# The first tile whose place comes from a table, moved ahead of the conditional blocks

**Profiler page.** The page is one execution under the profiler, slowest core; times in us unless marked ns, Lnnn a source line. Parts: engine busy times, 40 slices in busy tenths (PEclk is TensorE's granted clock), DMA queues, the critical chain, the costliest instruction groups (busy, mean ns, idle before and its releaser), DMA issues.

```text
span 513.0 us, 8552 instructions
## 1 busy us (share of the span) xinstructions
PE 460.3 (90%) x2153; PEld 349.8 (68%) x2154; DVE 237.1 (46%) x446; ACT 306.4 (60%) x513; POOL 232.6 (45%) x152
## 2 busy tenths in 40 slices
PE   1079997999996799999999999999999999999991
PEld 1054655557675688788888888888888888888740
DVE  6999999896975221252212212222122221222257
ACT  1597999884524266476574665756657557466510
POOL 1100000756762690691780880385484078633252
PEclk9999999997989799999999999999999999999996
DMA  8719400405567563164254353146146223764469
GB/s 285 289 69 380 167 0 2 166 2 215 201 230 242 182 217 140 51 220 144 71 195 144 107 180 123 62 145 223 53 144 214 62 74 112 209 178 140 128 235 338
DMA packets 32835, 81.31 MB, mean 158 GB/s; under 512 B 3825, under 2 KB 3825, under 8 KB 32817
## 3 DMA queue, kind: packets, MB, share of 16 engines
q0 software_dynamic: 11888, 42.88, 24.4%
q1 hardware_dynamic: 20352, 37.17, 21.5%
q10 hardware_dynamic: 576, 1.05, 0.5%
HBM read 51.81 MB, written 29.28 MB: 158 GB/s over the span
## 4 chain that ended last, share of the span: by engine, by line
PE 72%; DVE 16%; DMA 6%; issue 2%; ACT 1%; SPq 1%; POOLq 1%; POOL 0%; DVEq 0%; ACTq 0%
PE ps L1350 56%; PE ps L1283 6%; PE ps L1340 3%; PE ps L1382 3%; PE ps L1310 2%; DMA rows<-grouped 2%; DVE stats L872 2%; DVE xn L841 1%; DMA x<-in_x_dram 1%; DVE xn L843 1%; DVE cmaxp L819 1%; DMA first_slot<-results,yrow_i 1%; DMA grouped<-zero 1%; DVE x L891 1%; DVE x L1212 1%
## 5 line engine op out<-in xcount | busy, mean ns | idle before, releaser
L1350 PE MATMUL ps<-wsplit,rT 128*128 (+1 forms) x864 | 213.0, 402 | 3.3 <-issue 2.8
L1350 PEld LDWEIGHTS ps<-wsplit,rT 128*128 128x128 f32 x864 | 161.4, 190 | 40.1 <-issue 3.4
L1350 PE MATMUL ps<-wsplit,hT 128*128 (+1 forms) x432 | 110.8, 406 | 2.2 <-DVE hT L967 1.6
L439 POOL TENSOR_TENSOR wsplit<-wraw,wsplit 128x2048 fp32r<-128x2048 f32 x22 | 101.4, 4609 | 1.8
L1350 PEld LDWEIGHTS ps<-wsplit,hT 128*128 128x128 f32 x432 | 79.6, 191 | 19.0 <-issue 2.6
L437 POOL TENSOR_SCALAR wsplit<-wraw 128x2048 fp32r<-128x2048 f32 x22 | 42.2, 1919 | 110.1 <-PE ps L1350 96.1
L963 DVE TENSOR_TENSOR hid<-ps,sg 128x512 f32<-128x512 f32 x36 | 24.9, 692 | 145.3 <-PE ps L1350 137.3
L627 ACT ACTIVATE yt<-ps 128x512 f32<-128x512 f32 x36 | 21.6, 599 | 87.7 <-PE ps L1350 87.7
L455 POOL DMA_INDIRECT grouped<-x,slot_i x32 | 34.9, 1090 | 85.6 <-DVE x L906 76.2
L967 DVE TENSOR_TENSOR hT<-ps,hT 128x512 fp32r<-128x512 f32 x36 | 24.9, 692 | 92.8 <-ACT hT L620 92.8
L1283 PE MATMUL ps<-cT,xT 128*128 128x512 f32 x128 | 62.8, 638 | 0.9 <-ACT xT L589 0.9
(11 more groups left out here) (187 smaller groups left out, 494.6 us busy)
## 6 DMA issues: line engine op xcount, KB each, us to landing
rows<-grouped SPq DMA_DIRECT2D x37, 260.0 KB, 2.7
results<-yt SPq DMA_DIRECT2D x36, 256.0 KB, 2.0
wraw<-in_L_ffn_Wg_dram POOLq DMA_DIRECT2D x8, 1024.0 KB, 5.9
wraw<-in_L_ffn_Wu_dram POOLq DMA_DIRECT2D x8, 1024.0 KB, 5.8
wraw<-in_L_ffn_Wd_dram POOLq DMA_DIRECT2D x8, 1024.0 KB, 5.8
x<-in_x_dram SPq DMA_DIRECT2D x8, 512.0 KB, 9.6
results<-zero SPq DMA_DIRECT2D x1, 3840.0 KB, 15.2
out_dram<-x SPq DMA_DIRECT2D x12, 256.0 KB, 4.1
```

The source lines that it names most:

```text
L439: nc.gpsimd.tensor_tensor(low, wraw[:, stage, :, :], high.bitcast(F32), ALU.subtract).then_inc((w_split, w_first_two, w_ready)[m], 1)
L1350: last = nc.tensor.matmul(bank[:, :], xT_[:, xp, k, :], w(wp, k), start=(k == 0 and xp + wp == 0), stop=(k == KC - 1 and xp == 1))
```

**Timings so far.**

| what | value |
|---|---|
| median of 3 runs (lowest, highest) | 511.98 us (511.26, 517.61) |
| the profiled execution, its own time | 514.91 us |
| its span in the profile | 513.0 us |
| TensorE busy with matmuls | 460.3 us (90%) |
| ScalarE busy | 306.4 us (60%) |
| VectorE busy | 237.1 us (46%) |
| GpSimd busy | 232.6 us (45%) |
| chain that ended last: TensorE, VectorE, DMA | 72%, 16%, 6% |
| loads of rows from `grouped`, median from issue to landing | 2.7 us (37 of them) |

**Reference program.**

```python
def reference(x, ctx, Wr, Wg, Wu, Wd):            # x, ctx: 4 x 512 x 512
    xq = quant_dequant_act_1x128(layernorm(x))    # fp8 e4m3 grid, one scale per 128 values
    cq = quant_dequant_weight_128x128(ctx)        # fp8 e4m3 grid, one scale per 128 x 128 block
    x = x + einsum('emk,enk->emn', xq, cq)
    h = layernorm(x)
    probs = softmax(h @ Wr)                       # 8 experts
    topk_w, topk_idx = top_k(probs, 2)
    topk_w = topk_w / sum(topk_w)
    y = zeros_like(h)
    for i in range(8):
        w_i = sum(topk_w * (topk_idx == i))
        y += w_i * ((silu(h @ Wg[i]) * (h @ Wu[i])) @ Wd[i])   # Wg, Wu, Wd: 512 x 512
    return x + y
```

**Change tried.** Tile 2 (`EARLY`) is taken out of the conditional blocks and is written ahead of them on every engine; TensorE's loop body now runs from the transposes of one tile's rows to the gate and up products of the next. The queue of SyncE loads the rows of tiles 2 and 3 behind one pad each, and the other pads follow; GpSimd's pads stand behind its first weight load for expert 1. The inputs of the exponential are formed earlier on VectorE, and ScalarE takes the exponential and tile 2's rows ahead of tile 0's result. TensorE turns tile 2's rows in the middle of tile 0's down product. The last tile's result is stored by ScalarE's queue.

```diff
@@ -247,7 +247,7 @@
         w_split, w_first_two, w_ready = sem("w_split"), sem("w_first_two"), sem("w_ready")
         w_high = sem("w_high")
         early_cleared, early_shift = sem("early_cleared"), sem("early_shift")
-        counts_done, first_padded = sem("counts_done"), sem("first_padded")
+        counts_done, first_padded, second_padded = sem("counts_done"), sem("first_padded"), sem("second_padded")
         padded_pool = sem("padded_pool")
         rows_known, dve_h = sem("rows_known"), sem("dve_h")
         diag_ready, rows_mixed, row_moved = sem("diag_ready"), sem("rows_mixed"), sem("row_moved")
@@ -296,8 +296,8 @@
                 return nc.s_assert_within((tiles_ & bits_below) + least, least, least + min(bits_below, NTILE - NFULL),
                                           skip_runtime_bounds_check_because="no more than NTILE - NFULL tiles lie beyond NFULL")
 
-            first = [begin(b, EARLY) for b in range(BITS + 1)]
-            return tiles_, first, [begin(b, EARLY - 1) for b in range(BITS + 1)]
+            first = [begin(b, EARLY + 1) for b in range(BITS + 1)]
+            return tiles_, first, [begin(b, EARLY) for b in range(BITS + 1)]
 
         def tiles_of(eng, tile, always, tiles_, first, before_):
 
@@ -360,11 +360,14 @@
             sp.wait_ge(rows_ready, 1)
             load_early_rows(1)
 
+            def pad_tile(t, done):
+                expert_ = sp.value_load(tab[0:1, T_WREADY + t:T_WREADY + t + 1], min_val=1, max_val=E)
+                pad = sp.value_load(tab[0:1, ds(expert_ + (T_PAD - 1), 1)], min_val=0, max_val=ZROW - P)
+                sp.dma_start(grouped[ds(pad, P), :], zero[:, :]).then_inc(done, 16)
+
+
             sp.wait_ge(table_ready, 1)
-            expert_ = sp.value_load(tab[0:1, T_WREADY + EARLY:T_WREADY + EARLY + 1], min_val=1, max_val=E)
-            first_pad = sp.value_load(tab[0:1, ds(expert_ + (T_PAD - 1), 1)], min_val=0, max_val=ZROW - P)
-            sp.dma_start(grouped[ds(first_pad, P), :], zero[:, :]).then_inc(first_padded, 16)
-            numbers = tile_numbers(sp)
+            pad_tile(EARLY, first_padded)
             for parity in scattered[2]:
                 sp.wait_ge(parity, 16 * (NT - EARLY_TILES))
             sp.wait_ge(first_padded, 16)
@@ -377,13 +380,19 @@
                 sp.wait_ge(yt_ready, t + 1)
                 sp.dma_start(results[ds(t * P, P), :], yt[:, :]).then_inc(yt_stored, 16)
 
-            sp.wait_ge(rows_ready, 2)
-            load_rows(2)
+            sp.wait_ge(rows_ready, EARLY)
+            load_rows(EARLY)
+            pad_tile(EARLY + 1, second_padded)
+            sp.wait_ge(results_cleared, 16)
+            sp.wait_ge(second_padded, 16)
+            sp.wait_ge(rows_ready, EARLY + 1)
+            load_rows(EARLY + 1)
             for e in range(PADS_BY_SP):
                 pad_expert(sp, e)
+            store_result(0)
+            numbers = tile_numbers(sp)
             sp.wait_ge(padded, 16 * (PADS_BY_SP + 1))
             sp.wait_ge(padded_pool, 16 * (E - PADS_BY_SP))
-            sp.wait_ge(results_cleared, 16)
 
             def rows_and_result(t, p):
 
@@ -393,12 +402,11 @@
                 sp.dma_start(results[ds(p * P - P, P), :], yt[:, :]).then_inc(yt_stored, 16)
 
             def always(first, before_):
-                with sp.Fori(0, NFULL - EARLY) as i:
+                with sp.Fori(0, NFULL - EARLY - 1) as i:
                     rows_and_result(first + i, before_ + i)
 
             tiles_of(sp, rows_and_result, always, *numbers)
             store_result(table_value(sp, T_LAST, NFULL - 2, NTILE - 2))
-            store_result(table_value(sp, T_LAST + 1, NFULL - 1, NTILE - 1))
 
             for n, i in enumerate(mixed_by_dve):
                 sp.wait_ge(row_ready, n + 1)
@@ -469,13 +477,13 @@
             scatter(2, 0)
             scatter(3, 0)
             scatter(3, 1)
-            pool.wait_ge(rows_loaded, 16 * (EARLY + 1))
-            for e in range(PADS_BY_SP, E):
-                pad_expert(pool, e, padded_pool)
 
             pool.wait_ge(rows_ready, EARLY + 1)
             wait_alone(pool, w_first_two, 1)
             load_weights(1, 0, 0)
+            pool.wait_ge(rows_loaded, 16 * (EARLY + 2))
+            for e in range(PADS_BY_SP, E):
+                pad_expert(pool, e, padded_pool)
             wait_alone(pool, w_ready, 1)
             load_weights(1, 1, 1)
             pool.wait_ge(mix_ready, 1)
@@ -745,14 +753,14 @@
             high_rows(1)
             high_hid(0)
             silu(1)
+            act.wait_ge(exp_in, 1)
+            nc.scalar.activation(expo2, expo, ACT.Exp).then_inc(exp_done, 1)
+            normalise_rows(2)
             act.wait_ge(table_ready, 1)
             numbers = tile_numbers(act)
+            high_rows(2)
             result(0, True)
             high_hid(1)
-            normalise_rows(2)
-            high_rows(2)
-            act.wait_ge(exp_in, 1)
-            nc.scalar.activation(expo2, expo, ACT.Exp).then_inc(exp_done, 1)
 
             def tile(t, p):
                 act.wait_ge(hid_ready, t)
@@ -763,11 +771,16 @@
                 high_hid(t)
 
             def always(first, before_):
-                with act.Fori(0, NFULL - EARLY) as i:
+                with act.Fori(0, NFULL - EARLY - 1) as i:
                     tile(first + i, before_ + i)
 
+            tile(EARLY, EARLY - 1)
             tiles_of(act, tile, always, *numbers)
-            result(table_value(act, T_LAST + 1, NFULL - 1, NTILE - 1))
+
+            last_tile = table_value(act, T_LAST + 1, NFULL - 1, NTILE - 1)
+            result(last_tile)
+            act.wait_ge(yt_ready, last_tile + 1)
+            act.dma_start(results[ds(last_tile * P, P), :], yt[:, :]).then_inc(yt_stored, 16)
 
             for n, i in enumerate(MIXED_BY_PE):
                 act.wait_ge(rows_mixed, n + 1)
@@ -1159,6 +1172,7 @@
                 m.link(V.tensor_tensor(small[:, 1, :], slot_f[:, 0, :], slot_f[:, 1, :], ALU.max))
                 m.link(V.tensor_copy(yrow_i[:, :, :], small[:, 0:2, :].rearrange("p a t -> p t a")))
 
+            def exponents():
                 m.link(V.tensor_reduce(m_all[:, :], lg_all[:, :, :], AX_X, ALU.max))
                 m.link(V.tensor_tensor(expo, lg_all[:, :, :], m_all[:, :].unsqueeze(2).broadcast_to([P, NT, E]), ALU.subtract))
                 V.tensor_tensor(expo, expo, x1[:, :, C_RSTD:C_RSTD + 1].broadcast_to([P, NT, E]), ALU.mult).then_inc(exp_in, 1)
@@ -1184,18 +1198,18 @@
                 m.close()
 
             low_hid(0)
+            exponents()
             low_weights(2, 1, w_ready)
             gate(1)
             result_rows()
+            low_rows(2)
+            mix_weights()
+            low_hid(1)
 
             def tile(t, p):
                 gate(t)
                 low_rows(t + 1)
                 low_hid(t)
-
-            low_hid(1)
-            low_rows(2)
-            mix_weights()
 
             def always(first, before_):
                 tile(first, before_)
@@ -1203,9 +1217,10 @@
                 tile(first + 1, before_ + 1)
                 dve.wait_ge(mix_ready, 1)
                 weight_diagonals()
-                with dve.Fori(2, NFULL - EARLY) as i:
+                with dve.Fori(2, NFULL - EARLY - 1) as i:
                     tile(first + i, before_ + i)
 
+            tile(EARLY, EARLY - 1)
             tiles_of(dve, tile, always, *tile_numbers(dve))
 
             def mix(buf, i, which, done):
@@ -1351,9 +1366,10 @@
                                                 stop=(k == KC - 1 and xp == 1))
                 return last
 
-            def gate_up(t):
-                slot_ = expert_of(t)
-                ready = pe.value_load(tab[0:1, ds(T_WREADY + t, 1)], min_val=1, max_val=E)
+            def weights_of(t):
+                return expert_of(t), pe.value_load(tab[0:1, ds(T_WREADY + t, 1)], min_val=1, max_val=E)
+
+            def gate_up(t, slot_, ready):
                 pe.wait_ge(w_ready, ready)
                 pe.wait_ge(rT_low, t + 1)
                 for m, bank in ((0, ps_g), (1, ps_u)):
@@ -1498,26 +1514,34 @@
 
             pe.wait_ge(table_ready, 1)
             numbers = tile_numbers(pe)
+            weights_ = weights_of(EARLY)
             nc.tensor.transpose(ps_ident, ident[:, :], ident[:, :]).then_inc(ident_turned, 1)
             pe.wait_ge(w_ready, 1)
             pe.wait_ge(hT_low, 1)
-            products(ps_y, hT, first_weights(2)).then_inc(tiles_done, 1)
+            products(ps_y, hT, first_weights(2), 0, KC // 2 - 1)
+            turn_rows(EARLY).then_inc(rT_formed, 1)
+            products(ps_y, hT, first_weights(2), KC // 2, KC - 1).then_inc(tiles_done, 1)
             turn_hid(1)
-            turn_rows(2).then_inc(rT_formed, 1)
-
-
-            def tile(t, p):
-                gate_up(t)
+            gate_up(EARLY, *weights_)
+
+            def finish(t, p):
                 turn_rows(t + 1).then_inc(rT_formed, 1)
                 down(p)
                 turn_hid(t)
 
```

(17 more changed lines are left out.)

**Predicted.** TensorE was taken to bound the kernel from about 181 us on, waiting for rows before that. Savings of 3.8 and 6.2 us (10.0) less 1.5 gave 8.5 us, so 503.5 us, range 500.8 to 508.5.

**Outcome.** Change in run time: -0.44%.

| what | before | after |
|---|---|---|
| median | 513.6 us (20 runs, 511.26 to 517.61) | 510.91 us (20 runs, 509.06 to 514.17) |
| ratio to before | | 0.9956, 95% interval 0.9939 to 0.9974 |
| the profiled execution, its own time | 514.91 us | 510.89 us |
| its span in the profile | 513.0 us | 509.6 us |
| TensorE busy with matmuls | 460.3 us (90%) | 458.6 us (90%) |

The change makes the kernel faster by 0.44%, about 2.3 us by the ratio and 2.7 by the medians. The forecast was 503.5 us with a range from 500.8 to 508.5 us, worked out from 511.98 us, the median of the first three runs before. The time lies above the range, and the gain is under a third of the 8.5 us that were forecast. A run over 1.5% above the fastest of its kernel counts as slow and stays out of the ratios; here that is one run, in the experiment with tile 4's own pad.

What follows compares the result with a forecast made beforehand.

Steps and rivals of the forecast that it cites:

- The earlier rows of tiles 2 and 3: Before the gate and up products of tiles 2 and 3: 3.8 us saved, then 6.2 more, 10.0 in all.
- The cost at tile 4: Tile 4's rows wait for all pads and GpSimd's pads for tile 3's rows, perhaps landing late: 1.5 us put back.
- The second expert's split weights should be ready in time: GpSimd's split of the second expert's weights: expected ready in time, with no us set against it.
- The last store's new queue saves a few tenths at most: At the kernel's end, the last tile's store on a new queue: a few tenths of a us saved at most.
- The rival, a gap in each turn of the regrouped loop: TensorE gap of 0.5 us in some 33 tiles: 16.5 us lost against 8.5 won, 520 us; over 2% slower 0.05.

**Why the prediction was wrong.**

**The earlier rows of tiles 2 and 3: right, and the cause of the gain.** The forecast was that tile 2's gate and up products would start 3.8 us earlier and tile 3's 10.0 us earlier, because tile 2's rows are normalised and turned earlier and tile 3's rows wait for one pad (the DMA write of zeros that fills up an expert's last rows) in place of eight. They started 4.84 us earlier (165.31 to 160.47) and 11.0 us earlier (180.75 to 169.75). This is the main cause of the measured outcome: the kernel is 0.44% faster, 510.91 us against 513.6, because these two tiles no longer wait, and no faster than that because 8.0 of the 11.0 us were lost again at tile 4 and at the end. Some 3.1 of the 11.0 us are clock, which the forecast does not name. Before, two groups of products ran right behind waits of TensorE (2.82 and 2.09 us idle): the 24 of tile 2 took 7.39 us at a mean granted clock of 0.77, and 12 more took 4.60 us at 0.62. In the changed kernel the same groups have no wait ahead of them, run at 1.00 and take 5.86 and 3.03 us.

**The cost at tile 4: the right place, the wrong size; this is the first step that failed.** The forecast put 1.5 us on tile 4's rows, which still wait for all eight zero pads; 5.4 us were lost (tile 4's products came 14.63 us after tile 3's, in place of 9.26). The 1.5 us was worked out from no row, although the forecast quotes a load of rows that took 7.02 us beside the weight loads; the last pad of the old kernel, which it read at 2.95 us, had been sent before those loads. By pulling the rows and a weight load forward the change made pads, a result's store and weight loads of 1 MB share the same few microseconds. The DMA engines were busy for all of the time that the last pad was under way (share 1.01, 378 GB/s), and it took 6.36 us. Of the 5.4 us TensorE lost 3.02 waiting. Another 1.6 went to the clock, which the forecast did not count: behind the wait the 12 products ran at a mean granted clock of 0.62 and took 4.60 in place of 3.03 us. That the wait for all pads held TensorE there was shown by a run in which tile 4's rows wait for one pad of their own: tile 4's products then came 9.27 us after tile 3's. That the weight loads slow the pads was shown by two runs. With GpSimd's pads ahead of its loads, so that both loads ran beside SyncE's pads, the last pad took 9.73 us and the kernel 514.16 (ratio to before 1.0006). With both loads held until all pads had landed it took under 4 us, but the rows and the weights then came late and the kernel took 518.92 (1.0089).

**"The second expert's split weights should be ready in time": they were, but with little to spare.** GpSimd splits these weights into high and low parts, and tile 5's gate and up products wait for them. Before, they were ready 6.5 us ahead of those products (192.77 and 199.26); in the changed kernel they were ready 2.2 us earlier, at 190.60, and the products started at 193.64. So they did not cause the miss. But together the 6.5 and the 2.2 us allow a gain of 8.7 us at tile 5 and no more, just over the 8.5 that the forecast needed. Without any loss at tile 4 its products would have come 18.5 us after tile 3's, at 188.3, and waited 2.3 us. That is why the run with tile 4's own pad won only 0.7 of the 5.4 us at tile 5: TensorE stopped there for 2.21 us, and the weights came later than in the changed kernel, since one of their loads took 9.26 us. The code shows that part of this bound is a choice. The gate and up products wait for a count (`w_ready`) that GpSimd raises only behind its third split, that of the down weights, which they do not read; the second split had ended at 182.59. No run tried a wait for the first two alone.

**"The last store's new queue saves a few tenths at most": it cost about 2 us; this is the second step that failed.** The store left 3.96 us after the last down product's start, as before (3.94): nothing was saved. But the store had also kept the output rows behind it in SyncE's queue. Freed of it, SyncE sends them 2.1 us ahead of the store, which then takes 5.26 instead of 3.58 us, and the gather that waits for it in the chain takes 6.46 instead of 5.60. With the store alone put back the kernel took 508.26 us (ratio 0.9912, interval 0.9874 to 0.9951; the changed kernel's is 0.9956, 0.9939 to 0.9974) and the store 3.57. Put back in a kernel that also had GpSimd's pads ahead of its loads, it won 1.8 us by the ratios. With the store on ScalarE's queue and SyncE's output rows held until the last result was formed it took 509.51 us (0.9927, 0.9898 to 0.9957) and the store 4.15, which points to the order more than to the queue. The Trainium skill states in "DMA: Bandwidth & Descriptors", section "Issuing engines are not separate DMA queues", that transfers started by different engines end up on the same 16 DMA engines and interleave there. The traces agree, with 5.26 us for the store beside the output rows and 3.57 to 3.60 ahead of them.

**The rival, a gap in each turn of the regrouped loop: it did not come.** From 184.38 to 193.64 a tile takes 9.26 us, as before, and from tile 4's products to the last down product the loops take 298.00 us, against 298.35 before.

The sum in the profiled executions: 11.0 us won at tile 3, 5.4 lost at tile 4, 2.6 lost at the end (24.64 to 27.22 us), which leaves 3.0 of the measured 3.4; the rest is the 0.35 us of the loops. How far the 2.6 is the store's alone is known to within the other runs' ends, 24.64 to 25.35 us with the store first and 26.93 to 27.88 with the output rows free to go ahead.

**What to carry to other kernels.**

Before counting a wait as won, list what the released engine and queues will start earlier and give each transfer the time it has beside the others, not the one it had alone; where the DMA engines are full, a new order only picks who waits. A wait that stays can also cost clock: the 3.02 us of waiting at tile 4 cost 1.6 more in the products behind it, while waits of 1.34 and 2.21 us in the run with tile 4's own pad cost none (3.06 us for 12 products, 5.85 for 24). Check the next two inputs of the bottleneck as well: the gain ends where the tightest of them comes, here split weights that had 6.5 us to spare and came only 2.2 us earlier themselves. A store that blocks a queue can be keeping less urgent transfers out of its own way, so moving it needs something else that holds those back.

**What the runs showed that was not expected.**

ScalarE lost 89 us of work (306.4 to 217.1), and that made the steady stretch no shorter. Before, a tile in the loops loaded an activation table twice, once for the normalised rows and once for the silu; after, no load is left in the loops. The groups of ScalarE's table loads, before and after (line, engine, operation, count | busy us, mean ns | idle before):

```profile
L616 ACT ACT_TABLE_LOAD x35 | 44.9, 1283 | 0.6
L606 ACT ACT_TABLE_LOAD x34 | 43.6, 1283 | 0.6
```

```profile
L624 ACT ACT_TABLE_LOAD x2 | 2.6, 1283 | 0.0
```

That the exponential now stands ahead of a first tile outside the loops, so that the loops begin with the silu's table in place, is an explanation that was only argued. TensorE had no gap in the loops before (302.92 us busy of 303.00), and so there was nothing to win there.

What moves beside a transfer decides its time: a pad of 260 KB that landed in 2.06 us before the weight loads began took 6.36 us beside one of them, a result's store and other pads, and 9.73 us beside two of them in the run with GpSimd's pads ahead of its loads.
